# Last layer of a four-layer attention and FFN kernel: first projections by token halves, accumulation five experts behind, upper parts of three experts on ScalarE

### What does this kernel compute?

```python
# cut to what matters; x is 16 x 64 x 128
g = softmax(x @ Wg + bg, over the tokens of a sequence)  # 16 x 64 x 16
g = g where it is among the 4 largest of its sequence and expert, else 0
for e in range(16):
    h1 = relu(x @ w1[e] + b1[e])
    h2 = relu(h1 @ w2[e] + b2[e])
    out += g[:, :, e] * (h2 @ w3[e] + b3[e])
y = x + out
```

### What does the change do?

The logits go to ACC in place of a PSUM slot of their own. As soon as the first half of the tokens stands in columns, the first halves of `h1.0` and `h1.1` are projected, ahead of the transposes of the second half; their second halves follow the second half of the logits. The accumulation of expert e runs six iterations after its `h2` in place of four, and the evicted h2 has six buffers in place of four (two of them in `gate_ring`, which this layer does not use otherwise). For experts 1, 2 and 3 the upper part of h1 is written by a second activation of ScalarE straight from PSUM, ahead of the full-width one; VectorE then only subtracts. The small transposition of the gates, and the bias term made from it, move to a later place in the loops of TensorE and VectorE. Of the diff, the semaphores' declarations and the list of PSUM jobs (which follows TensorE's order) are left out.

```diff
-L3_LAG = 3
+L3_LAG = 5
+HI_ON_ACT = (1, 2, 3)
...
-        A2 = HID
+        A2 = HID + [gate_ring[:, i, :] for i in range(2)]
...
# ScalarE, relu(m, e)
-                if m == 2 and e >= 4:
-                    act.wait_ge(l3_gated, e - 3)
-                act.activation(A1[e % 2] if m == 1 else A2[e % 4], slot(name), ACT.Relu,
+                if m == 2 and e >= 6:
+                    act.wait_ge(l3_gated, e - 5)
+                if m == 1 and e in HI_ON_ACT:
+                    if e >= 2:
+                        wait_full(act, f"h2.{e - 2}")
+                    act.activation(A1_hi[e % 2], slot(name), ACT.Relu, bias=row("b1_3")[:, e:e + 1])\
+                        .then_inc(a1_upper, 1)
+                act.activation(A1[e % 2] if m == 1 else A2[e % 6], slot(name), ACT.Relu,
                                bias=row(f"b{m}_3")[:, e:e + 1]).then_inc(read(name), 1)
...
# VectorE
-            wait_full(dve, "lg", 1)
+            dve.wait_ge(logits_full, 1)
...
-                settle(dve.tensor_copy(A1_hi[e % 2], A1[e % 2]))
+                if e in HI_ON_ACT:
+                    dve.wait_ge(a1_upper, HI_ON_ACT.index(e) + 1)
+                else:
+                    settle(dve.tensor_copy(A1_hi[e % 2], A1[e % 2]))
...
-            dve.tensor_scalar(logits, slot("lg")[:, 0:128], col("bg"), None, ALU.add).then_inc(read("lg"), 1)
-            wait_read(dve, "lg")
+            settle(dve.tensor_scalar(logits, ACC[:, 0:128], col("bg"), None, ALU.add))
...
-            first_parts(3)
-            wait_full(dve, "vt", 1)
-            dve.tensor_copy(small[:, 256:384], slot("vt")[:, 0:128]).then_inc(read("vt"), 1)
-            wait_read(dve, "vt")
-            settle(dve.tensor_tensor(rest, rowgate, over(row("b3_3"), T), ALU.mult))
-            settle(dve.tensor_reduce(outbias, rest, AX.X, ALU.add))
+            for e in range(3, L3_LAG + 1):
+                first_parts(e)
+
+            def output_bias():
+                ...  # the five lines taken out above, from wait_full(dve, "vt", 1) on
+
             for e in range(16):
                 if e + L3_LAG + 1 < 16:
                     first_parts(e + L3_LAG + 1)
...
-                dve.tensor_tensor(A3[e % 2], A2[e % 4], SPREAD[i], ALU.mult).then_inc(l3_gated, 1)
+                dve.tensor_tensor(A3[e % 2], A2[e % 6], SPREAD[i], ALU.mult).then_inc(l3_gated, 1)
+                if e == 3:
+                    output_bias()
...
# TensorE
             for p in range(2):
                 rows_to_columns(8, p)
-                s = take(pe, "lg") if p == 0 else slot("lg")
                 columns_there(8, p)
                 for t in range(4 * p, 4 * p + 4):
-                    ins = pe.matmul(s[:, 0:128], weight("wg_pad")[:, 112 - 16 * t:240 - 16 * t],
+                    ins = pe.matmul(ACC[:, 0:128], weight("wg_pad")[:, 112 - 16 * t:240 - 16 * t],
                                     XT[0][:, 128 * t:128 * t + 128], start=t == 0, stop=t == T - 1)
-            done(ins, "lg")
-            pe.wait_ge(ff_lo, FF_PARTS["w3"] + 2)
-            pe.wait_ge(w3_lo, 4)
-            project_parts("h1.0", w3(0, 0), (X_hi, X_lo))
+                if p == 1:
+                    ins.then_inc(logits_full, 1)
+                pe.wait_ge(ff_lo, FF_PARTS["w3"] + 1 + p)
+                if p == 0:
+                    pe.wait_ge(w3_lo, 4)
+                for e in range(2):
+                    name = f"h1.{e}"
+                    s = take(pe, name) if p == 0 else slot(name)
+                    done(in_parts(half(s, p), w3(0, e), columns_of((X_hi, X_lo), 512 * p, 512)), name)
             for e in range(16 + L3_LAG + 1):
-                if e < 15:
+                if 1 <= e < 15:
                     project_parts(f"h1.{e + 1}", w3(0, e + 1), (X_hi, X_lo))
...
-                if e == L3_LAG:
+                if e == L3_LAG + 3:
                     s = take(pe, "vt")
```

More of the change, by code:

```diff
@@ L218, in psum_plan @@
     columns(8, 0)
-    job("lg", 1, 1)
+    job("h1.0", 2, 1)
+    job("h1.1", 2, 1)
     columns(8, 1)
-    job("h1.0", 2, 1)
-    for e in range(16 + L3_LAG):
-        if e < 15:
+    for e in range(16):
+        if 1 <= e < 15:
             job(f"h1.{e + 1}", 2, 1)
-        if e < 16:
-            job(f"h2.{e}", 2, 1)
-        if e == L3_LAG:
+        job(f"h2.{e}", 2, 1)
+        if e == L3_LAG + 3:
             job("vt", 1, 1)
@@ L449, in build @@
         a1_parts = sem("a1_parts")
+        a1_upper = sem("a1_upper")
         qkv_hi = sem("qkv_hi")
@@ L460, in build @@
         y1_ready = sem("y1_ready")
+        logits_full = sem("logits_full")
         l3_shift = sem("l3_shift")
@@ L1437, in _ @@
                 .then_inc(l3_val, 1)
-            first_parts(3)
-            wait_full(dve, "vt", 1)
-            dve.tensor_copy(small[:, 256:384], slot("vt")[:, 0:128]).then_inc(read("vt"), 1)
-            wait_read(dve, "vt")
-            settle(dve.tensor_tensor(rest, rowgate, over(row("b3_3"), T), ALU.mult))
-            settle(dve.tensor_reduce(outbias, rest, AX.X, ALU.add))
+            for e in range(3, L3_LAG + 1):
+                first_parts(e)
+            def output_bias():
+                wait_full(dve, "vt", 1)
+                dve.tensor_copy(small[:, 256:384], slot("vt")[:, 0:128]).then_inc(read("vt"), 1)
+                wait_read(dve, "vt")
+                settle(dve.tensor_tensor(rest, rowgate, over(row("b3_3"), T), ALU.mult))
+                settle(dve.tensor_reduce(outbias, rest, AX.X, ALU.add))
             for e in range(16):
@@ L1895, in _ @@
             attention_out(3)
+            w3 = lambda m, e: (w_l3_hi[m][:, e, :], w_l3_lo[:, m, e, :])
             for p in range(2):
                 rows_to_columns(8, p)
-                s = take(pe, "lg") if p == 0 else slot("lg")
                 columns_there(8, p)
                 for t in range(4 * p, 4 * p + 4):
-                    ins = pe.matmul(s[:, 0:128], weight("wg_pad")[:, 112 - 16 * t:240 - 16 * t],
+                    ins = pe.matmul(ACC[:, 0:128], weight("wg_pad")[:, 112 - 16 * t:240 - 16 * t],
                                     XT[0][:, 128 * t:128 * t + 128], start=t == 0, stop=t == T - 1)
-            done(ins, "lg")
-            pe.wait_ge(ff_lo, FF_PARTS["w3"] + 2)
-            pe.wait_ge(w3_lo, 4)
-            w3 = lambda m, e: (w_l3_hi[m][:, e, :], w_l3_lo[:, m, e, :])
-            project_parts("h1.0", w3(0, 0), (X_hi, X_lo))
+                if p == 1:
[7 more added lines that the diff above has]
+                    done(in_parts(half(s, p), w3(0, e), columns_of((X_hi, X_lo), 512 * p, 512)), name)
             for e in range(16 + L3_LAG + 1):
-                if e < 15:
+                if 1 <= e < 15:
                     project_parts(f"h1.{e + 1}", w3(0, e + 1), (X_hi, X_lo))
```

### Where does the old version spend its time?

How to read it: one execution, slowest core, us unless ns; L and a number is a source line. 1 busy time by engine, 2 the same in 40 slices (tenths; PEclk the granted TensorE clock), 3 DMA queues, 4 the chain that set the end, 5 groups by cost and what they waited for, 6 DMA issues and landing times. The chain is left out here.

```text
span 720.1 us, 12767 instructions
## 1 busy us (share of the span) xinstructions
PE 596.9 (83%) x5205; PEld 475.4 (66%) x5205; DVE 493.5 (69%) x821; ACT 225.5 (31%) x409; POOL 317.9 (44%) x286
## 2 busy tenths in 40 slices
PE   3696777778945988979999999999897388688996
PEld 1255744566844576868898888888894334466886
DVE  3787387766466748668797977888662747576665
ACT  0265416542203442121221304040203047354440
POOL 6332134100014369659796969687506248100000
PEclk9899998969987899989999999999999789889998
DMA  9900060000000106958595959587712000008301
GB/s 274 307 2 2 1 230 1 2 1 1 1 0 0 21 11 156 246 119 210 130 249 108 257 115 238 122 208 167 185 65 113 0 1 1 1 4 310 128 32 29
DMA packets 25993, 72.89 MB, mean 101 GB/s; under 512 B 5632, under 2 KB 11504, under 8 KB 25328
## 3 DMA queue, kind: packets, MB, share of 16 engines
q1 hardware_dynamic: 23248, 65.24, 34.7%
q10 hardware_dynamic: 2688, 6.84, 3.1%
HBM read 66.76 MB, written 1.11 MB: 94 GB/s over the span
## 5 line engine op out<-in xcount | busy, mean ns | idle before, releaser
L1609 PEld LDWEIGHTS psum<-stage,big 128*128 128x128 f32 x1280 | 153.7, 193 | 8.4 <-DVE big L1452 2.2
L1609 PE MATMUL psum<-stage,big 128*128 128x128 f32 x1280 | 156.2, 277 | 3.2 <-DVE big L1452 1.8
L609 POOL TENSOR_TENSOR rstd<-vareps,minus_half 128x4 f32<-128x4 f32 x22 | 22.8, 1038 | 186.9 <-DVE vareps L967 186.9
L682 POOL TENSOR_TENSOR big<-big 128x512 f32<-128x512 f32 x43 | 55.1, 1282 | 9.5 <-DVE big L1311 9.4
L1311 DVE TENSOR_TENSOR big<-psum,big 128x1024 f32<-128x1024 f32 x43 | 52.4, 1220 | 7.4 <-PE psum L1486 4.0
L1484 PE MATMUL psum<-KX_r,ctxR_sb_r 128*128 128x512 f32 x128 | 55.3, 432 | 0.0
L1486 PE MATMUL psum<-KX_r,PT_r 128*128 128x512 f32 x128 | 50.8, 397 | 0.0
L1485 PE MATMUL psum<-stage_r,PT_r 128*128 128x512 f32 x128 | 50.5, 395 | 0.0
L833 ACT ACTIVATE KX_r<-stage 128x1280 fp32r<-128x1280 f32 x8 | 10.2, 1270 | 127.8 <-DMA stage<-in_w_l 127.8
L1539 PEld LDWEIGHTS psum<-consts_sb,PB 128*128 128x128 f32 x192 | 23.1, 153 | 39.5 <-ACT PB L772 34.5
L1021 DVE TENSOR_REDUCE mx<-psum 128x16 f32<-128x1024 f32 x24 | 29.3, 1222 | 24.0 <-PE psum L1527 23.9
(11 more groups left out here) (265 smaller groups left out, 1383.0 us busy)
## 6 DMA issues: line engine op xcount, KB each, us to landing
stage<-in_w_l SPq DMA_DIRECT2D x16, 512.0 KB, 7.3
gate_ring<-kept_outputs SPq DMA_DIRECT2D x32, 256.0 KB, 8.5
VX<-kept_outputs SPq DMA_DIRECT2D x32, 256.0 KB, 4.6
stage<-in_w_l ACTq DMA_DIRECT2D x1, 4224.0 KB, 30.8
OC<-kept_outputs SPq DMA_DIRECT2D x16, 256.0 KB, 10.0
XT<-kept_outputs SPq DMA_DIRECT2D x16, 256.0 KB, 8.8
small<-kept_outputs SPq DMA_DIRECT2D x16, 256.0 KB, 8.1
PB<-kept_outputs SPq DMA_DIRECT2D x16, 256.0 KB, 6.3
```

The lines of the kernel that those rows point to most:

```text
L682: settle(pool.tensor_tensor(yb[:, :, 0:4, :], yb[:, :, 0:4, :], yb[:, :, 4:8, :], ALU.add))
L1609: ins = pe.matmul(ACC[:, 128 * t:128 * t + 128], x[:, 128 * t:128 * t + 128], w, start=first and t % 4 == 0, stop=True, skip_group_check=True)
```

### What were the times without the change?

| | us |
|---|---|
| median of 3 runs | 722.45 |
| range of the runs | 721.44 to 723.61 |
| the profiled execution, its own time | 721.96 |
| span of its trace | 720.1 |
| TensorE matmul busy in the span | 596.9 (83%) |
| VectorE busy | 493.5 (69%) |
| ScalarE busy | 225.5 (31%) |
| GpSimd busy | 317.9 (44%) |

### What was expected?

TensorE was taken to bound the layer from the first accumulation on; four more projections of 1.36 us, less 1.2 us for a later first accumulation, gain 4.2 us, giving 718.2 us, range 715.6 to 720.6.

### Faster or slower?

The edit saved 0.92% of the run time.

Over the first four executions of each, the changed kernel took 715.8 us (714.76 to 718.14) and the kernel before 722.98 us (721.44 to 723.61): ratio 0.9908, 95% interval 0.9879 to 0.9938, 4 to 9 us less. The profiled execution took 715.96 us, its span is 714.1 us.

The account below looks back on a forecast made before the run.

Parts of the forecast that it names:

- Bound and mechanism: Last layer: TensorE bounds it from the first accumulation on; only the start-up before can shrink, with four more projections run there.
- The sum: Start-up of the last layer: four more projections of 1.36 us, less a first accumulation 1.2 us later, gain 4.2 us.
- VectorE's relief: Start-up: three casts of 0.69 us leave VectorE, saving 2.1 us; fifth expert's h2 starts near 649.4 instead of 652.15.
- The early halves: Ahead of the second transposes: they fill a 1.38 us gap but overrun it, bringing first parts forward at most half a microsecond.
- The strongest way to the other side: Start-up: ScalarE's doubled activations and the early halves' overrun delay the first gates over 5 us; time 723.5 us.

### Why was the prediction right, and where it was not?

The main cause of the measured outcome is the longer lag: the third product of an expert is added up six iterations after its h2 (the second product) in place of four, so that fifteen projections in place of eleven stand ahead of the first accumulation, which is the first use of the gates. Two other parts of the change could go: the early halves (the first halves of the first two experts' first products, `h1.0` and `h1.1`, ahead of the second transposes) and ScalarE's second activations. With only the lag left, its buffers and the small moves of the bias term and the logits, the kernel was as fast as with all of the change (717.5 us against 718.6, in the same session, where the kernel before took 721.8). With only the lag put back to three it was as slow as before (723.3 us, ratio 1.0003); there the other parts did bring the first accumulation 1.9 us sooner, but behind a wait of TensorE of 4.47 us, after which the granted clock was 0.64 for 4 us, 1.7 us of that were lost again. The last stretch, from the first transposes of the last feed-forward part to the end, says the same: 97.7 us before, 94.3 and 93.3 in two traces of the changed kernel, 93.7 with only the lag left, 97.5 with only the lag put back.

The lag was not tried without the moves. The bias term's move comes with it in part: left in its old place in VectorE's queue, while TensorE's transposition went behind the sixth h2 with the longer lag, VectorE would wait for a transposition that itself waits for parts that VectorE makes later. How much of the gain needs the moves stays open.

*Bound and mechanism: right.* The prediction said that the steady stretch cannot shrink, that the start-up ahead of the first accumulation can, and that the longer lag puts four more projections in front of the first gates. The trace of the change shows TensorE busy 10.00 of 10 us in the steady stretch, fifteen projections ahead of the first accumulation in place of eleven, and the wait of 1.75 us for the first gates gone.

*The sum: right in size.* The forecast was four projections of 1.36 us, less 1.2 us by which the first accumulation comes later: 4.2 us. Measured against the first transposes, the first accumulation came 2.15 and 1.22 us later in the two traces of the change, so that the stretch won 3.3 and 4.3 us; with only the lag left it came 1.62 us later, and 4 x 1.37 - 1.62 = 3.9 us is just what that trace gained (3.93).

*The medians: 7.2 us first, about 4 in the end.* The first comparison had four executions a side, and they came out apart by more than the change is worth: 2.7 of the 6.0 us between the two traces lay ahead of the first transposes, in instructions that no part of the change touches. Windows of 28 to 36 us, first the kernel before, then the one after, show where it begins; the third number from the end is the granted clock:

```profile
28.00:32.00 4.00, 2.09 (x9) 1.85 (x10) 3.12 (x3) 1.87 (x2) 2.08 (x2) 0.74 1.05 443
32.00:36.00 4.00, 4.00 (x52) 1.74 (x50) 1.79 (x2) 1.22 (x3) 1.78 (x1) 0.83 0.90 160
```

```profile
28.00:32.00 4.00, 2.52 (x22) 1.23 (x18) 2.74 (x3) 2.25 (x3) 1.90 (x1) 1.00 0.96 404
32.00:36.00 4.00, 3.43 (x56) 1.86 (x53) 3.13 (x3) 2.16 (x4) 2.54 (x2) 1.00 0.92 167
```

At 34 us the trace after is 2.0 us ahead (the same matmuls start at 34.00 us before and at 32.00 after; 0.4 of it lay ahead of 28 us), and its clock was granted in full where that of before was not. Over all executions the kernel before had a median of 722.17 us (41 of them, 717.67 to 728.04) and the changed kernel one of 718.03 us (14, 713.48 to 721.67), 4.1 us apart. The Trainium skill, page "TensorE: Matmul & The Clock Gate", section "Part 1: The HAM clock gate (the "warmup" mystery)", says that the window in which the clock gate watches TensorE is free-running and does not start anew with a kernel, so that the same kernel differs from run to run. These traces do differ in that way: the last stretch starts from 617.4 to 622.9 us behind the same instructions. That the phase of this window made the difference here is not shown. The prediction's range had no term for such a spread, and that its lower end, 715.6 us, was not passed by the first median was luck.

*VectorE's relief: the step that failed.* The prediction held that 2.1 us saved on VectorE, since ScalarE writes the upper parts of three h1, lets the fifth expert's `h2` start 2.75 us earlier. It did start earlier, 2.16 and 3.10 us nearer the first transposes in the two traces of the change. But with all casts back on VectorE, in the kernel with only the lag left, it started 2.6 us earlier too (27.12 us into the stretch, against 29.71), with ScalarE's upper parts and without the early halves no earlier than that (27.23), and the last step of the top-k, which chooses the gates, came no later there (22.04 us) than in the two traces of the change (22.99 and 22.04). So the term came out nearly as forecast by luck. What the prediction passed over is the moved bias term. Before, VectorE stood behind the small transposition of the gates and its bias steps, and only then cast the fifth expert's h1 into its upper part. VectorE's timeline, before:

```profile
649.17 0.29 DVE L1440 COPY small<-psum 128x128 f32<-128x128 f32 x1 [1.85 <-PE psum L1918]
649.50 0.29 DVE L1442 TENSOR_TENSOR small<-small,rows_sb 128x128 f32<-128x128 f32 x1
649.83 0.29 DVE L1443 TENSOR_REDUCE small<-small 128x8 f32<-128x128 f32 x1
650.15 0.69 DVE L1411 CAST XN_r<-PB 128x1024 fp32r<-128x1024 f32 x1
```

ScalarE had that h1 ready at 647.7 us (an activation that starts at 646.58 and takes 1.11), so the cast came 2.4 us late. In the kernel with only the lag left the cast follows its activation after 0.40 us of idling. By itself the move shows no gain, since with the lag put back it was there too and the time was that of before.

*The early halves: more at first, and mostly given back.* The prediction gave them half a microsecond at most. They brought `h2.0`, the first expert's second product, 2.1 us nearer to the first transposes (12.31 us against 14.41 before). Half of `h1.0` was done by then, and TensorE, kept busy, had the full clock when the second transposes came: 0.60 us for the four, where the first kernel needed 1.08. But the parts of `h1.0` were not ready, TensorE idled 2.58 us, and its clock fell to the lower of its two levels. By the second expert's `h2.1` the changed kernel (17.59 us in) was behind the one with only the lag left (16.70). In the second trace of the change, where the clock came back sooner, it was level (16.69), and its last stretch was 0.4 us shorter than with only the lag left; with only the lag put back to three, where the clock stayed full behind the same wait, `h2.1` started at 15.20. What the early halves give seems to hang on the clock behind that wait. Windows of the changed kernel, first trace:

```profile
628.00:632.00 4.00, 1.49 (x6) 0.88 (x6) 2.52 (x6) 3.28 (x4) 0.00 (x0) 0.93 0.00 0
632.00:636.00 4.00, 3.92 (x9) 3.14 (x10) 3.71 (x18) 1.01 (x2) 0.00 (x0) 0.50 0.01 2
636.00:640.00 4.00, 4.00 (x14) 3.12 (x13) 0.19 (x1) 2.55 (x4) 0.00 (x0) 0.72 0.00 0
```

*The strongest way to the other side* was ScalarE, with doubled activations, holding up the top-k. It did not come: the first gates were used 33.65 and 32.71 us into the stretch, 1.8 and 0.9 us later than before (31.84) and not over 5, and the longer lag had work for TensorE until then.

### What carries over to other kernels?

When a pipeline's first use of a late operand (here gates that go through memory) is what its start-up waits for, put more independent work in front of that use; speeding up the engines ahead of it moves the wait, as the 4.47 us wait shows that TensorE had ahead of the first accumulation with only the lag put back. Look for small late jobs that stand in the queue ahead of the next operand: here the next cast came 2.4 us late behind them. And before a difference of half a per cent is put down to a change, compare the time to the first changed instruction: here it differed by up to 5.5 us between single executions.

### What did the runs show of the hardware?

The same wait did not always cost the same clock. The changed kernel idled 2.58 us ahead of `h2.0` in both of its traces, and so did the kernel with only the lag put back to three. In the first trace of the changed kernel the granted clock was 0.50 for the next 4 us and 0.72 for the 4 after; in the second trace of the very same kernel it was 0.57 in the 4 us from 630 us and then 1.00; with the lag put back it stayed at 1.00 in the windows from 626 to 638 us. Why is not shown:

```profile
630.66 0.80 PE L1500 MATMUL psum<-XN_r,stage_r 128*128 128x512 f32 x1 [2.58 <-DVE ON_r L1422]
...
632.11 0.63 PE L1500 MATMUL psum<-XN_r,stage_r 128*128 128x512 f32 x1
```

```profile
629.74 0.49 PE L1500 MATMUL psum<-XN_r,stage_r 128*128 128x512 f32 x1 [2.58 <-DVE ON_r L1422]
...
630.54 0.39 PE L1500 MATMUL psum<-XN_r,stage_r 128*128 128x512 f32 x1
```

The first fence is the second trace of the changed kernel, the second the kernel with the lag put back: the first two matmuls of this line behind the wait took 0.80 and 0.63 us in the one, 0.49 and 0.39 in the other. The full clock is 2.4 GHz, the lower 1.2.
